# The inverse norms of two local-attention layers: one power on GpSimd, or three Newton steps

### What is the reference?

```python
def l2norm(t):
    return t / jnp.clip(jnp.linalg.norm(t, axis=-1, keepdims=True), 1e-12)

def _layer(x, wqkv, qs, ksc, wo, ...):          # called for 2 layers
    b, n, _ = x.shape                           # 2, 1024 (width 128)
    qkv = shift_token(x) @ wqkv                 # 3 * 8 heads * 64
    q, k, v = jnp.split(qkv, 3, axis=-1)
    q, k, v = (to_heads(q), to_heads(k), to_heads(v))
    q = l2norm(q) * qs
    k = l2norm(k) * ksc
    q, k = rotary_xpos(q, k)
    o = local_attention(q, k, v)                # windows of 64, softmax
    ...
```

### What does the change do?

GpSimd's single power instruction is replaced. VectorE, after the clamp, takes a first guess from the bits of the sum (shift right by one, then the constant 1597463007 minus that, on integers) and multiplies the sum by -0.5. GpSimd runs three Newton steps y = y * (1.5 + x * y * y) on 16 values per partition, four instructions each, every one waiting for the one before through a semaphore. Two small buffers are added.

```diff
+        ry = sb("ry", [P, 2, 2 * H2])
+        rt = sb("rt", [P, 2, 2 * H2])
...
-            ch.link(dve.memset(half_c[:, :], -0.5))
+            ch.link(dve.memset(half_c[:, :], 1.5))
...
                     dve.tensor_scalar(ss[:, par, :], ss[:, par, :], 1e-24, None, ALU.max).then_inc(s_d_cl, 1)
+                    dve.wait_ge(s_d_cl, 4 * n + 1)
+                    dve.tensor_scalar(ry[:, par, :].bitcast(U32), ss[:, par, :].bitcast(U32), 1, None,
+                                      ALU.logical_shift_right).then_inc(s_d_cl, 1)
+                    dve.wait_ge(s_d_cl, 4 * n + 2)
+                    dve.tensor_scalar(ss[:, par, :], ss[:, par, :], -0.5, None, ALU.mult).then_inc(s_d_cl, 1)
+                    dve.tensor_scalar(ry[:, par, :].bitcast(I32), ry[:, par, :].bitcast(I32), -1.0, 1597463007.0,
+                                      ALU.mult, ALU.add).then_inc(s_d_cl, 1)
...
-                    pool.wait_ge(s_d_cl, n + 1)
-                    pool.tensor_tensor(ss[:, par, :], ss[:, par, :], half_c[:, :], ALU.pow).then_inc(s_d_rn, 1)
+                    pool.wait_ge(s_d_cl, 4 * n + 4)
+                    x, y, w = ss[:, par, :], ry[:, par, :], rt[:, par, :]
+                    for i in range(3):
+                        if i:
+                            pool.wait_ge(s_d_rn, 12 * n + 4 * i)
+                        pool.tensor_tensor(w, y, y, ALU.mult).then_inc(s_d_rn, 1)
+                        pool.wait_ge(s_d_rn, 12 * n + 4 * i + 1)
+                        pool.tensor_tensor(w, w, x, ALU.mult).then_inc(s_d_rn, 1)
+                        pool.wait_ge(s_d_rn, 12 * n + 4 * i + 2)
+                        pool.tensor_tensor(w, w, half_c[:, :], ALU.add).then_inc(s_d_rn, 1)
+                        pool.wait_ge(s_d_rn, 12 * n + 4 * i + 3)
+                        pool.tensor_tensor(y, y, w, ALU.mult).then_inc(s_d_rn, 1)
                     pool.wait_ge(s_d_add, n + 1)
-                    pool.wait_ge(s_d_rn, n + 1)
+                    pool.wait_ge(s_d_rn, 12 * n + 12)
                     v = kq.rearrange("p (h d) -> p h d", d=HD2)
-                    pool.tensor_tensor(v, v, ss[:, par, :].unsqueeze(2).to_broadcast([P, 2 * H2, HD2]), ALU.mult)\
+                    pool.tensor_tensor(v, v, ry[:, par, :].unsqueeze(2).to_broadcast([P, 2 * H2, HD2]), ALU.mult)\
                         .then_inc(s_d_kq, 1)
```

More of the change, by code:

```diff
@@ L8 @@
 U32 = mybir.dt.uint32
+I32 = mybir.dt.int32
 ALU = mybir.AluOpType
```

### What did one profiled run look like?

One profiled execution on the slowest core, in us unless ns is written; L12 is line 12 of the kernel. 1 busy time (PEld: TensorE's weight loads), 2 busy tenths in 40 slices (PEclk: granted clock), 3 DMA queues, 4 the chain that ended last, 5 costly groups with the idle time before them and its releaser, 6 DMA issues.

```text
span 1916.1 us, 32865 instructions
## 1 busy us (share of the span) xinstructions
PE 1620.6 (85%) x11278; PEld 999.4 (52%) x11278; DVE 1218.9 (64%) x2713; ACT 922.3 (48%) x2162; POOL 382.7 (20%) x211
## 2 busy tenths in 40 slices
PE   6999999999986996399899898999478777687766
PEld 4777777777763332245455454455245554255553
DVE  6777676667755577545666567466667744577744
ACT  2444444444432332256677577565246553356632
POOL 1000000000001233200000000000178860388821
PEclk9999999999996998657878788578789997799978
DMA  4000000000000001200000000000100000000000
GB/s 115 1 1 1 0 0 0 0 0 0 0 1 0 0 0 44 88 23 24 20 6 24 24 22 15 12 2 1 50 1 0 0 1 1 1 1 0 1 1 22
DMA packets 25963, 24.11 MB, mean 13 GB/s; under 512 B 4834, under 2 KB 19500, under 8 KB 25804
## 3 DMA queue, kind: packets, MB, share of 16 engines
q1 hardware_dynamic: 25836, 22.52, 3.9%
HBM read 18.32 MB, written 4.19 MB: 12 GB/s over the span
## 4 chain that ended last, share of the span: by engine, by line
PE 63%; POOL 13%; DVE 11%; issue 8%; ACT 2%; SPq 1%; DMA 1%; POOLq 0%; DVEq 0%; ACTq 0%
PE ps L559 12%; PE ps L820 7%; PE ps L590 6%; PE ps L601 6%; PE ps L764 5%; PE ps L790 5%; POOL ss L1904 4%; POOL probsT L1915 3%; PE ps L782 2%; DVE arena L1325 2%; PE ps L724 2%; POOL q_st L1902 2%; PE ps L828 2%; PE ps L718 2%; PE ps L546 2%
## 5 line engine op out<-in xcount | busy, mean ns | idle before, releaser
L1325 DVE CUSTOM_DVE_ANT_0 arena<-ps,arena 128x128 f32<-128x128 f32 (+7 forms) x258 | 194.3, 753 | 196.7 <-PE ps L764 149.5
L1693 ACT ACTIVATE probs<-arena,negmax 128x128 f32<-128x128 f32 (+7 forms) x258 | 199.8, 775 | 59.2 <-DVE negmax L1328 56.2
L1148 DVE TENSOR_REDUCE negmax<-ps 128x1 f32<-128x1024 f32 x128 | 150.8, 1220 | 76.1 <-PE ps L590 76.1
L820 PE MATMUL ps<-ident,probs 128*128 128x128 f32 x832 | 187.2, 351 | 8.0 <-ACT probsT L1719 3.6
L1719 ACT COPY probsT<-ps 128x512 f32<-128x512 f32 (+3 forms) x256 | 127.3, 497 | 117.8 <-PE ps L820 117.3
L1592 ACT ACTIVATE probs<-ps,negmax 128x1024 f32<-128x1024 f32 x128 | 142.7, 1115 | 76.3 <-DVE negmax L1148 76.0
L820 PEld LDWEIGHTS ps<-ident,probs 128*128 128x128 f32 x832 | 112.1, 172 | 99.0 <-issue 85.1
L1598 ACT COPY probsT<-ps 128x512 f32<-128x512 f32 x128 | 75.0, 586 | 177.7 <-PE ps L601 177.7
L601 PEld LDWEIGHTS ps<-ident,probs 128*128 128x128 f32 x1024 | 114.7, 141 | 58.4 <-issue 53.5
L1782 ACT ACTIVATE probsT<-ps,d_nm 128x128 f32<-128x128 f32 x256 | 90.1, 378 | 99.1 <-DVE d_nm L1484 99.1
L601 PE MATMUL ps<-ident,probs 128*128 128x128 f32 x1024 | 136.3, 276 | 0.0
(11 more groups left out here) (251 smaller groups left out, 3102.8 us busy)
## 6 DMA issues: line engine op xcount, KB each, us to landing
c_parts<-arena SPq DMA_DIRECT2D x4, 768.0 KB, 4.5
yT<-c_parts SPq DMA_DIRECT2D x64, 48.0 KB
arena<-in_L_ffn_w_dram SPq DMA_DIRECT2D x3, 512.0 KB
work<-in_L_ffn_wqkv_dram SPq DMA_DIRECT2D x1, 1536.0 KB
q_st<-c_parts SPq DMA_DIRECT2D x32, 48.0 KB
k_st<-c_parts SPq DMA_DIRECT2D x32, 48.0 KB
x_sb<-in_L_attn_x_dram SPq DMA_DIRECT2D x2, 512.0 KB, 4.6
yT<-c_parts SPq DMA_DIRECT2D x32, 32.0 KB
```

The source lines that it names most:

```text
L820: ins = pe.transpose(ps[:, 4, kt * P:(kt + 1) * P], probs[:, u % NPB, kt * P:(kt + 1) * P], ident[:, :])
L1148: dve.tensor_reduce(negmax[:, u:u + 1], s2, AX_X, ALU.max, negate=True)\
L1325: dve.tensor_tensor_reduce(c_sb[:, u % 2, 0:w], s2, c_T[:, j, SEQ - w:SEQ], 1.0, -3.0e38, ALU.add, ALU.max, cmax[:, u:u + 1]).then_inc(s_c ...
L1693: act.activation(probs[:, u % NPB, 0:w], c_sb[:, u % 2, 0:w], ACT.Exp, bias=negmax[:, u:u + 1], accum_out=rowsum[:, CU * b + u:CU * b + u ...
```

### How long did it take before?

| | before |
|---|---|
| time, median of 3 runs | 1935.53 us (1928.72 to 1944.67) |
| profiled execution, its own time | 1917.95 us |
| profiled execution, span | 1916.1 us |
| PE busy | 1620.6 us (85%) |
| DVE busy | 1218.9 us (64%) |
| ACT busy | 922.3 us (48%) |
| POOL busy | 382.7 us (20%) |
| share of POOL in the chain that ended last | 13% |
| granted TensorE clock, mean | 0.87 |

### Faster or slower?

Change in run time: +1.1%.

| | before | after |
|---|---|---|
| time, median of 16 runs each | 1938.56 us (1919.75 to 1948.61) | 1958.49 us (1946.31 to 1972.87) |
| profiled execution, its own time | 1917.95 us | 1953.79 us |
| profiled execution, span | 1916.1 us | 1952.0 us |
| POOL busy, instructions | 382.7 us, 211 | 374.4 us, 563 |
| DVE busy, instructions | 1218.9 us, 2713 | 1234.2 us, 2809 |

The changed kernel is slower: the ratio of the times is 1.0114, with a 95% interval of 1.0079 to 1.0150, and the medians lie 19.9 us apart (the quotient of the two medians alone is 1.0103). In the experiments some executions of a kernel ran slower at a lower granted clock: ratios and medians there are of the undisturbed ones, and the profile of the kernel with two Newton steps is the only one that is of a disturbed one.

A forecast was written before the change was run, and what follows sets the result against it. No engine was taken as full; each tile's loop through DVE, GpSimd and PE bounds the kernel. 0.9 + 0.6 us less 0.26 and some 0.6 us spare gave about 0.6 us a tile, times 32, 19 us: 1955 us, range 1928 to 1984.

The forecast's parts named there:

- Slower by about 19 us, 1955 us: Whole kernel: about 0.6 us more a tile over 32 tiles, 19 us; slower by over 1% had chance 0.48.
- Twelve at 0.32 us are 3.8 us, 0.9 us more than the power: GpSimd's chain: twelve dependent 16-value instructions at 0.32 us each, 3.8 us, replace the power, lengthening it by 0.9 us.
- VectorE's three instructions add 0.6 us in front of the reciprocal: VectorE, ahead of the row-sum reciprocal: three small new instructions of some 0.2 us each, together 0.6 us.
- Less 0.86 us of spare time: Each tile: spare time absorbs part of the lengthening, 0.26 us before the reciprocal and some 0.6 us in other tiles.
- GpSimd waits 2.5 us a tile: GpSimd, before the probabilities: it waits 78.6 us over 32 tiles, 2.5 us each, for the reciprocal of the row sums.
- VectorE is held until GpSimd is through: VectorE's clamp: it took 1.10 us, seemingly held until GpSimd's multiplication ended, so a later multiplication delays clamp, guess and reciprocal.
- A faster GpSimd can gain little: GpSimd in each tile: as it waits 2.5 us for the reciprocal, speeding it up was claimed to gain little.
- The way to a faster kernel: GpSimd's chain: twelve instructions nearer 0.15 us take 1.8 us instead of 2.91, giving 1923 us; faster by over 1%: 0.12.

### Why was the prediction right, and where its steps were not?

**The main cause.** The change lengthened a chain on GpSimd that stands in every tile's step, and put three more instructions beside it on VectorE. From the start of the small work to the multiplication of q or k it was 3.05 us with the power and is 3.59 us with twelve instructions at 0.30 us. GpSimd has idle time in nearly every step, but the 0.54 us are not taken from it, because the end of that multiplication also releases VectorE, whose small SBUF-to-SBUF instructions are held until then: in many long steps the product of the row maxima, in the steady short ones the clamp, the guess or what follows them. The exponentials or the reciprocal come next, and with them GpSimd's next tile. Where such a hold sets the step, a long one went from 12.70 to 13.17 us and a short one from 10.06 to 10.70 us. Of the 30 intervals, 10 were long (over 12 us) before and 11 after, and the product was held in 6 and in 9 of them. The table splits the steps of the profiled executions, one of each kernel, in us. The chain is from the start of the probability multiplication to the end of the multiplication of q or k, the rest from there to the next probability multiplication (both over the 27 or 28 steps of a kernel that show them), the interval the mean of all 30, and the last column counts the idles of about 3.28 us, which mark a hold of the product where VectorE makes it.

| kernel | chain | rest | interval | idles of 3.28 |
|---|---|---|---|---|
| before | 9.36 | 1.81 | 11.12 | 6 |
| changed | 9.89 | 1.87 | 11.67 | 9 |
| GpSimd's half of the change alone | 9.90 | 1.69 | 11.45 | 9 |
| VectorE's half alone | 9.34 | 2.34 | 11.67 | 14 |
| changed, two Newton steps | 8.69 | 2.83 | 11.47 | 21 |
| changed, clamp and guess behind the reciprocal | 9.87 | 3.12 | 12.76 | 26 |
| two Newton steps, product on ScalarE | 8.68 | 1.70 | 10.34 | 2 |
| changed, product on ScalarE | 9.88 | 1.43 | 11.25 | 0 |

From before to changed the chain grew by 0.53 us and the rest did not shrink. Over the two layers the intervals make 16.5 us, with 3.0 us at the starts 19.6 us, and the medians differ by 19.9 us. The other rows show that the rest is no fixed spare time: it moves with what is held, from 1.43 to 3.12 us.

What is shown, and what not: GpSimd's half alone was at 1.0055 (1.0021 to 1.0088) of the time before, and taking four of the twelve instructions away brought the changed kernel from 1.0114 back to 1.0007, so the longer chain costs time. VectorE's half alone was at 1.0035 (0.9998 to 1.0071), not clear of zero, but its profiled execution had intervals as long as the changed kernel's. By the traces the two halves do not add up (0.32 and 0.55 us, together 0.55 us), by the times they may (0.55% and 0.35%, together 1.14%). How the loss divides between them is therefore open. Open too is why some steps are long without a hold of the product. In one of them before, of 12.79 us, VectorE waited 4.76 us for ScalarE's squares and TensorE 2.46 us for q.

**Slower by about 19 us, 1955 us.** It measured 1958.49 us, and 19.9 us slower. The direction and the place held; the size did too, but its terms did not, and that is partly luck.

**"Twelve at 0.32 us are 3.8 us, 0.9 us more than the power."** The price of one was nearly right: 0.22 us and 0.08 us of handoff. The difference was not: it is 0.54 us. The power's own handoff of 0.14 us to the multiplication goes with it, and was left standing on one side of the sum only; the rest is 12 times 0.02 us.

**"VectorE's three instructions add 0.6 us in front of the reciprocal."** Too much in a held step of the changed kernel. VectorE's four small instructions are the clamp, the shift, the multiplication by -0.5 and the integer subtraction. When the hold falls on the third of the four instructions and not on the clamp, only one is left to run after the release, and the short step lost 0.1 us to them. In the kernel with the power and VectorE's instructions, where the clamp was the one held, the short step took 10.8 us in place of 10.06, which is rather more than 0.6 us.

**"Less 0.86 us of spare time."** This term failed outright in the steady steps: there is no spare time where a hold closes the loop, and GpSimd's idle in front of the probability multiplications stayed what it was (79.2 us in place of 78.6). Of the 0.86 us, 0.26 us was read from one step, and the other 0.6 us from no row. Two terms too large and one subtraction too large cancelled: 0.9 + 0.6 - 0.86 was 0.6 us a tile, and 0.54 + 0.1 in the steady short steps is 0.6 as well, 0.55 in the mean of all. The number was right by luck to that extent.

**"GpSimd waits 2.5 us a tile."** That was the whole idle of 78.6 us over 32 tiles, and much of it lies in the first and last steps of the two walks. In the 28 steps between, GpSimd waited 1.8 us.

**"VectorE is held until GpSimd is through."** Right: in all eight profiled executions the instructions of VectorE's product, clamp and guess that took over 0.3 us, 234 of them, ended 0.02 to 0.04 us after one of GpSimd. But I read it of the clamp alone. The row that matters as much is the product of the maxima, which was held in some of the tiles already before (1.70 us at 1497.22, against 0.17 us).

**"A faster GpSimd can gain little."** With two Newton steps, a chain 0.65 us shorter than the power's, it gained nothing that the times show (1.0007, 0.9969 to 1.0044). The reason that I gave, GpSimd's wait for the reciprocal, was not the whole one: that wait is itself the other end of the hold. With the product on ScalarE as well the same short chain gave 0.9897 (0.9844 to 0.9950).

**The way to a faster kernel**, small instructions at 0.15 us with handoff, did not come: they cost 0.30 us, and twelve of them more than the power.

### What carries over to other kernels?

Price a chain of tiny dependent instructions by its pitch from start to start, handoff included, on both sides of the exchange: one slow instruction of 2.91 us was cheaper than twelve of 0.22 us. Where VectorE and GpSimd both work in SBUF, look in the timeline for tiny VectorE instructions that end together with one of GpSimd: their duration is in part a wait, though the profile books it as busy, and GpSimd's idle time may then be no slack. Move such an instruction off the critical path, or to an engine that is not held, before anyone shortens GpSimd's work.

### What did the runs show of the hardware?

- The power of 16 values per partition took 2.91 us on GpSimd, 13 times a multiplication or addition of the same shape at 0.22 us.
- A VectorE multiplication of 8 values per partition, 0.17 us undisturbed, took up to 1.85 us in the changed kernel, and in the kernel with two steps 0.83 us in the mean. Holds also go the other way: 0.40 us in place of 0.21 us for a small GpSimd instruction behind a VectorE copy.
- The same step can cost much by phase alone. Four VectorE instructions moved behind the reciprocal, with the same work on every engine, took the kernel from 1.0114 to 1.0281.
- PE's clock is low in some long steps. In the kernel before, after a wait of 2.46 us for q, the granted clock was 0.69 in the 4.7 us that followed, a mixture of the levels 1.2 and 2.4 GHz, and 1.00 in other steps that had the same wait. In the kernel after it was 0.69 in the 4.8 us at the same place. Over the two layers' stretches the mean granted clock was 0.92 and 0.90 before, 0.89 and 0.89 after. No run tells whether that is a part of the loss or comes of it; in the long steps of 12.70 and 13.17 us, whose product was held, no TensorE work stands in the chain.
